# A mixture-of-experts kernel without its last stage: experts' rows weighted on GpSimd and added to the output by accumulating indirect transfers

### What does this kernel compute?

```python
x = x + _L0_xattn_ref(...)   # sliding-window attention
x = x + _L0_ffn_ref(...)     # recurrent block
x = x + _L1_xattn_ref(...)   # full cross attention
x = x + _L1_ffn_ref(...)     # mixture of experts, below
...
gates = jax.nn.softmax(xf @ Wg.T, axis=-1)
topw, topi = jax.lax.top_k(gates, K)              # K = 2
C = int(round(K * T * CAP_RATIO / E))             # 2150, E = 8, T = 8192
...
within = cnt < C                                  # rows over the limit are dropped
pos = jnp.where(within, cnt, C)
buf = jnp.zeros((E, C + 1, D), xf.dtype).at[e_ord, pos].add(x_disp)[:, :C]
h = jax.nn.gelu(jnp.einsum('ecd,edh->ech', buf, W1) + b1[:, None, :], approximate=False)
y = jnp.einsum('ech,ehd->ecd', h, W2) + b2[:, None, :]
y_ord = y[e_ord, jnp.minimum(pos, C - 1)] * within[:, None].astype(y.dtype)
y_tk = y_ord.reshape(K, T, D).transpose(1, 0, 2)
out = jnp.einsum('tk,tkd->td', cw, y_tk)          # cw: weights, 0 where dropped
```

### Which lines change?

`close_full` writes `x3` straight to the output. A row of `xbuf` gets two elements more: the number of its token and its weight. `route` loads each block of `xn3` twice, once for each of the two choices, VectorE writes token and weight behind each row, and GpSimd scatters rows of 258 elements. Empty rows are set to zero with the number of a row behind the real output (2,176 such rows are added to it). In `experts` GpSimd reads token and weight of each chunk, multiplies each finished tile of `y` by the weights, and adds its rows to the output by an indirect DMA with an add as its operation. Before the first scatter of an expert it waits for all scatters of the expert before. `ybuf`, its stores and the stage `combine` are gone.

```diff
@@ -33,6 +33,7 @@
 CAPACITY = int(round(TOPK * TOKENS * 1.05 / EXPERTS))
 SLOT_TILES = -(-CAPACITY // P)
 SLOTS = SLOT_TILES * P
+XROW = D + 2
 NO_SLOT = float(1 << 20)
 SPLIT_ROWS = 3 * HD
 HIGH_BITS = 0xFFFFF000
@@ -186,7 +187,9 @@
         bv0 = s.sb("bv0", [P, 2, D])
         cos, sin = s.sb("cos", [P, SQ]), s.sb("sin", [P, SQ])
         ident = s.sb("ident", [P, P])
-        zero = s.sb("zero", [P, 2048])
+        ZROWS = 8
+        zero = [s.sb(f"zero{i}", [P, ZROWS, XROW]) for i in range(2)]
+        dump = s.sb("dump", [P, EXPERTS * SLOTS // P])
         ones = s.sb("ones", [P, 64])
         mask = s.sb("mask", [BATCH, SK], I32)
         bias = s.sb("bias", [BATCH, SK])
@@ -279,7 +283,8 @@
         def _(pool):
             nc.gpsimd.memset(minus_half[:, :], -0.5).then_inc(half_set, 1)
             nc.gpsimd.memset(ones[:, :], 1.0).then_inc(ones_set, 1)
-            nc.gpsimd.memset(zero[:, :], 0.0).then_inc(zero_set, 1)
+            for t in zero:
+                nc.gpsimd.memset(t[:, :, :], 0.0).then_inc(zero_set, 1)
             pool.wait_ge(half_set, 1)
 
             def power(n):
@@ -287,8 +292,11 @@
                 nc.gpsimd.tensor_tensor(rstd[:, :], var_eps[:, :], minus_half[:, :], ALU.pow).then_inc(rstd_done, 1)
 
             def zero_rows(k):
-                rows = d["xbuf"].rearrange("(p r) f -> p (r f)", p=P)
-                pool.dma_start(rows[:, k * 2048:(k + 1) * 2048], zero[:, :]).then_inc(xbuf_zeroed, 16)
+                t, rows = zero[k % 2], slice(k * ZROWS, (k + 1) * ZROWS)
+                at_least(pool, xbuf_zeroed[k % 2], 16 * (k // 2))
+                nc.gpsimd.tensor_copy(t[:, :, D], dump[:, rows]).then_inc(dump_set, 1)
+                pool.wait_ge(dump_set, k + 1)
+                pool.dma_start(d["xbuf"].rearrange("(p r) f -> p r f", p=P)[:, rows, :], t[:, :, :]).then_inc(xbuf_zeroed[k % 2], 16)
 
             def add(n, u):
                 pool.wait_ge(read, job(f"R{u}b", n) + 1)
@@ -305,7 +313,7 @@
             pool.wait_ge(ones_set, 1)
             pool.dma_start(d["ones1"].rearrange("(p f) -> p f", p=P), ones[:, :]).then_inc(ones_out, 16)
             power(1)
-            ZEROS = EXPERTS * SLOTS * D // P // 2048
+            ZEROS = EXPERTS * SLOTS // P // ZROWS
             for n in range(BATCH):
                 add(n, 0)
                 if n > 0:
@@ -318,14 +326,16 @@
                 low(n, 0)
                 low(n, 1)
                 if n == 0:
-                    pool.wait_ge(zero_set, 1)
+                    pool.wait_ge(zero_set, 2)
+                    pool.wait_ge(dump_in, 16)
                 for k in range(n * ZEROS // BATCH, (n + 1) * ZEROS // BATCH):
                     zero_rows(k)
                 add(n, 2)
                 add(n, 3)
             low(BATCH - 1, 2)
             low(BATCH - 1, 3)
-            pool.wait_ge(xbuf_zeroed, 16 * ZEROS)
+            for i in range(2):
+                pool.wait_ge(xbuf_zeroed[i], 16 * ((ZEROS + 1 - i) // 2))
             pool.wait_ge(ones_out, 16)
 
         @block.scalar
@@ -1752,7 +1762,7 @@
 
 
 
-    names = ("attn1", "x2", "x3", "wo1", "bo1") if last else ("attn0", "x", "x1", "wo0", "bo0")
+    names = ("attn1", "x2", "out", "wo1", "bo1") if last else ("attn0", "x", "x1", "wo0", "bo0")
     dattn, dres, dx, wo_d, bo_d = (d[k] for k in names)
     dattn = dattn.rearrange("(b g) (h r) q -> b (g h) r q", g=NG, h=GROUP)
     BUFS = 4
@@ -1807,7 +1817,8 @@
 
             def store_x(n):
                 sp.wait_ge(o_read, 2 * n + 2)
-                sp.dma_start(dx[n].rearrange("(i p) f -> p i f", p=P), x[n % BUFS][:, :, :]).then_inc(x_out[n % BUFS], 16)
+                rows = dx[n * SQ:(n + 1) * SQ] if last else dx[n]
+                sp.dma_start(rows.rearrange("(i p) f -> p i f", p=P), x[n % BUFS][:, :, :]).then_inc(x_out[n % BUFS], 16)
                 if last:
                     sp.wait_ge(xn_done, n + 1)
                     sp.dma_start(d["xn3"][n].rearrange("(i p) f -> p i f", p=P), xn[n % 2][:, :, :]).then_inc(xn_out[n % 2], 16)
@@ -2246,18 +2257,18 @@
         expert = s.sb("expert", [P, TOPK, TILES])
         within = s.sb("within", [P, TOPK, TILES])
         weight = s.sb("weight", [P, TOPK, TILES])
-        weight_t = s.sb("weight_t", [P, TILES, TOPK])
         row = s.sb("row", [P, TOPK, TILES])
-        row_u = s.sb("row_u", [P, TILES, TOPK], U32)
         to = s.sb("to", [P, TOPK, TILES])
         to_u = s.sb("to_u", [P, TILES, TOPK], U32)
         before = s.sb("before", [P, P], BF16)
         ones16 = s.sb("ones16", [P, P], BF16)
         BUFS = 4
-        xn = [s.sb(f"xn{i}", [P, QT, D]) for i in range(BUFS)]
+        xn = [[s.sb(f"xn{k}{i}", [P, QT, XROW]) for i in range(BUFS)] for k in range(TOPK)]
+        tail = s.sb("tail", [P, TOPK, TILES, 2])
         const_in, step = s.sem("const_in"), s.sem("step")
+        tail_done = s.sem("tail_done")
         sub_done, exp_done, chosen_done, counted = (s.sem(k) for k in ("sub_done", "exp_done", "chosen_done", "counted"))
-        routed, stored = s.sem("routed"), s.sem("stored")
+        routed = s.sem("routed")
         xn_in, scattered = s.sems("xn_in", BUFS), s.sems("scattered", BUFS)
         block = ctx.enter_context(nc.Block())
 
@@ -2268,27 +2279,27 @@
             sp.dma_start(number[:, :, :].rearrange("p t e -> p (t e)"), d["expert_no"].partition_broadcast(P)).then_inc(const_in, 16)
             sp.dma_start(before[:, :], d["before"]).then_inc(const_in, 16)
             sp.dma_start(ones16[:, :], d["ones16"]).then_inc(const_in, 16)
+            for k in range(TOPK):
+                sp.dma_start(tail[:, k, :, :], d["tails"]).then_inc(const_in, 16)
 
             for n in range(BATCH):
-                k = n % BUFS
+                i = n % BUFS
                 if n >= BUFS:
-                    sp.wait_ge(scattered[k], 16 * QT * TOPK * (n // BUFS))
-                sp.dma_start(xn[k][:, :, :], d["xn3"][n].rearrange("(i p) f -> p i f", p=P)).then_inc(xn_in[k], 16)
-            sp.wait_ge(routed, 1)
-            sp.dma_start(d["rows"], row_u[:, :, :].rearrange("p t k -> p (t k)")).then_inc(stored, 16)
-            sp.dma_start(d["weights"], weight_t[:, :, :].rearrange("p t k -> p (t k)")).then_inc(stored, 16)
-            sp.wait_ge(stored, 32)
+                    sp.wait_ge(scattered[i], 16 * QT * TOPK * (n // BUFS))
+                for k in range(TOPK):
+                    sp.dma_start(xn[k][i][:, :, 0:D], d["xn3"][n].rearrange("(i p) f -> p i f", p=P)).then_inc(xn_in[i], 16)
 
         @block.gpsimd
         def _(pool):
             pool.wait_ge(routed, 1)
 
             for n in range(BATCH):
-                pool.wait_ge(xn_in[n % BUFS], 16 * (n // BUFS + 1))
+                pool.wait_ge(xn_in[n % BUFS], 16 * TOPK * (n // BUFS + 1))
+                pool.wait_ge(tail_done, n + 1)
                 for i in range(QT):
                     for k in range(TOPK):
                         pool.indirect_dma_start(d["xbuf"], bass.IndirectOffsetOnAxis(to_u[:, n * QT + i, k:k + 1], 0),
-                                                xn[n % BUFS][:, i, :], None, bounds_check=EXPERTS * SLOTS - 1,
+                                                xn[k][n % BUFS][:, i, :], None, bounds_check=EXPERTS * SLOTS - 1,
                                                 oob_is_err=False).then_inc(scattered[n % BUFS], 16)
             for i in range(BUFS):
                 pool.wait_ge(scattered[i], 16 * QT * TOPK * BATCH // BUFS)
@@ -2360,9 +2371,14 @@
             link(v.tensor_scalar(within[:, :, :], within[:, :, :], -NO_SLOT, NO_SLOT, ALU.mult, ALU.add))
             link(v.tensor_tensor(to[:, :, :], row[:, :, :], within[:, :, :], ALU.add))
             turned = "p k t -> p t k"
-            link(v.tensor_copy(row_u[:, :, :], row[:, :, :].rearrange(turned)))
-            link(v.tensor_copy(weight_t[:, :, :], weight[:, :, :].rearrange(turned)))
+            link(v.tensor_copy(tail[:, :, :, 1], weight[:, :, :]))
             v.tensor_copy(to_u[:, :, :], to[:, :, :].rearrange(turned)).then_inc(routed, 1)
+            for n in range(BATCH):
+                if n >= BUFS:
+                    dve.wait_ge(scattered[n % BUFS], 16 * QT * TOPK * (n // BUFS))
+                for k in range(TOPK):
+                    ins = v.tensor_copy(xn[k][n % BUFS][:, :, D:XROW], tail[:, k, n * QT:(n + 1) * QT, :])
+                ins.then_inc(tail_done, 1)
 
 
 def experts(nc, d):
@@ -2390,7 +2406,9 @@
         w_cut = [s.sb(f"w_cut{i}", [P, 512]) for i in range(2)]
         b1 = [s.sb(f"b1{i}", [P, HC]) for i in range(2)]
         b2 = [s.sb(f"b2{i}", [P, D]) for i in range(2)]
-        x = [s.sb(f"x{i}", [P, QT, D]) for i in range(2)]
+        x = [s.sb(f"x{i}", [P, QT, XROW]) for i in range(2)]
+        to_token = [s.sb(f"to_token{i}", [P, QT], U32) for i in range(2)]
+        weight = [s.sb(f"weight{i}", [P, QT]) for i in range(2)]
         x_cut = [s.sb(f"x_cut{kc}", [P, SQ]) for kc in range(KC)]
```

(103 more changed lines are left out.)

### What did one profiled run look like?

The page is one execution under the profiler, slowest core; times in us unless marked ns, Lnnn a source line. Parts: engine busy times, 40 slices in busy tenths (PEclk is TensorE's granted clock), DMA queues, the critical chain, the costliest instruction groups (busy, mean ns, idle before and its releaser), DMA issues. The chain is left out here.

```text
span 5563.0 us, 90361 instructions
## 1 busy us (share of the span) xinstructions
PE 4885.3 (88%) x28783; PEld 2797.5 (50%) x28784; DVE 3922.8 (71%) x7706; ACT 2689.4 (48%) x3563; POOL 951.8 (17%) x722
## 2 busy tenths in 40 slices
PE   8979988996799999999999999999979119999970
PEld 4546656783344444444444344444337118888860
DVE  7766756655588888887888788888848217777753
ACT  2335542222266767776776677777641004344430
POOL 5620002214400001010000101010003440000016
PEclk9989999998799999999999999999978559999985
DMA  7666644216723233333323332332316331121225
GB/s 226 214 181 162 164 132 117 77 57 189 199 58 70 53 74 72 66 50 63 71 53 73 73 60 48 70 73 42 53 48 193 120 123 61 57 85 54 64 81 187
DMA packets 340005, 544.40 MB, mean 98 GB/s; under 512 B 50785, under 2 KB 251968, under 8 KB 337393
## 3 DMA queue, kind: packets, MB, share of 16 engines
q1 hardware_dynamic: 321456, 487.62, 35.4%
q0 software_dynamic: 14768, 50.51, 2.6%
q10 hardware_dynamic: 3360, 0.98, 0.1%
HBM read 271.54 MB, written 187.80 MB: 83 GB/s over the span
## 5 line engine op out<-in xcount | busy, mean ns | idle before, releaser
L1175 DVE TENSOR_REDUCE full_peak<-full_item 128x1 f32<-128x512 f32 (+2 forms) x3392 | 2036.4, 655 | 462.9 <-PE full_item L1242 457.3
L1145 ACT ACTIVATE full_prob<-full_score 128x1024 f32<-128x1024 f32 (+1 forms) x1792 | 1650.1, 960 | 641.6 <-PE full_score L1253 635.5
L1242 PE MATMUL full_item<-full_kst,full_qst 49*128 49x512 f32 (+1 forms) x4096 | 1204.3, 406 | 35.8 <-DVE full_peak L1175 23.9
L1253 PE MATMUL full_score<-full_qst,full_kst 51*128 51x512 f32 (+1 forms) x3328 | 1109.8, 448 | 20.9 <-ACT full_prob L1145 11.9
L1253 PEld LDWEIGHTS full_score<-full_qst,full_kst 51*128 51x128 f32 (+1 forms) x3328 | 480.1, 183 | 934.3 <-ACT full_prob L1145 599.5
L1267 PE MATMUL full_value<-full_prob,full_vaug 128*17 128x512 f32 x6656 | 886.9, 605 | 0.8 <-ACT full_raw L1132 0.7
L1242 PEld LDWEIGHTS full_item<-full_kst,full_qst 49*128 49x128 f32 x4096 | 630.1, 189 | 180.1 <-DVE full_peak L1175 130.2
L2505 ACT ACTIVATE moe_h<-moe_hbank,moe_b 128x512 f32<-128x512 f32 (+1 forms) x320 | 199.6, 624 | 460.5 <-PE moe_hbank L2598 457.0
L2608 PE MATMUL moe_ybank<-moe_w_both,moe_h_high 128*128 128x512 f32 x1088 | 389.2, 400 | 0.0
L744 DVE TENSOR_REDUCE win_peak<-win_item 128x2 f32<-128x384 f32 x512 | 262.0, 553 | 123.9 <-PE win_item L784 117.2
L718 ACT ACTIVATE win_prob<-win_score 128x768 f32<-128x768 f32 x256 | 207.4, 811 | 266.6 <-PE win_score L798 222.5
(11 more groups left out here) (272 smaller groups left out, 6969.3 us busy)
## 6 DMA issues: line engine op xcount, KB each, us to landing
full_kst<-full_high SPq DMA_DIRECT2D x256, 200.1 KB
full_ctxT<-in_ctxT SPq DMA_DIRECT2D x16, 1601.0 KB, 8.8
full_kst<-full_low SPq DMA_DIRECT2D x128, 200.1 KB
win_qst<-scratch_q SPq DMA_DIRECT2D x384, 64.0 KB, 2.8
full_qst<-scratch_q SPq DMA_DIRECT2D x384, 64.0 KB
scratch_xbuf<-ctxp_zero POOLq DMA_DIRECT2D x17, 1024.0 KB, 8.1
scratch_attn<-win_raw SPq DMA_DIRECT2D x64, 256.0 KB, 2.1
scratch_q<-open_parts SPq DMA_DIRECT2D x64, 256.0 KB, 3.8
```

The source lines that it names most:

```text
L1145: nc.scalar.activation(prob[h][(s.par * PAIRS + t) % 2][0:rows, 0:banks, :], score[u % 2][0:rows, 0:banks, :], ACT.Exp, scale=SCALE).then_ ...
L1175: nc.vector.tensor_reduce(peak[s.par][:, hq:hq + len(qts), c], src, AX, ALU.max).then_inc(item_read, 1)
L1242: ins = nc.tensor.matmul(ps[:, at:at + z - a], qst[s.slot][rows, h // 2, qt * P:(qt + 1) * P].bitcast(F32R), kst[s.slot][rows, h // 2, a:z ...
L1253: ins = nc.tensor.matmul(score[u % 2][0:z - a, kt % 2, :], kst[s.slot][rows, h // 2, a:z].bitcast(F32R), qst[s.slot][rows, h // 2, :].bitc ...
```

### What were the times without the change?

| what | value |
|---|---|
| time, median of 3 runs | 5576.17 us (5572.05 to 5576.94) |
| span of the profiled execution | 5563.0 us |
| TensorE matmul busy | 4885.3 us, 88% |
| VectorE busy | 3922.8 us, 71% |
| ScalarE busy | 2689.4 us, 48% |
| GpSimd busy | 951.8 us, 17% |
| HBM read, written | 271.54 MB, 187.80 MB |

### What did the forecast say?

It took TensorE to bound the experts stage (775 of 780 us) and GpSimd's chain of gathers the last stage. The terms -170 + 4 + 5 = -161 us gave 5,415 us, range 5,398 to 5,455.

### What happened to the run time?

Faster: a run takes 3.0% less time than it did.

The changed kernel takes 5406.36 us (median of four runs, 5405.13 to 5409.27) against 5576.32 us of the kernel before: 170 us less, a ratio of 0.9698 (95% interval 0.9685 to 0.9712). The profiled execution of the changed kernel has a span of 5407.4 us.

A forecast was written before the change was run, and what follows sets the result against it.

The forecast's parts named there:

- the forecast's first step: End of kernel: last stage's 178 us removed, about 8 us of weighting, issue, landing and closing barrier added, net -170 us.
- The sum it gave: Whole kernel: -170 us at the end, +4 in experts, +5 in route, together -161 us.
- What GpSimd pays for a tile: Experts: weighting about 0.6 us, issue 1.0 us; at about 2 us each, 136 make 270 of 780 idle us, expected hidden.
- The loss where VectorE and GpSimd meet, 4 us: Experts: GpSimd's added weightings and scatters expected hidden, with some 4 us lost where the two engines meet.
- Route, 5 us: Route, bound by 128 scatters in 163 us: second load of each block and rows of 1,032 bytes cost 5 us more.
- the 26 us that rows of odd length might have cost: Route, a less far off way to slower: each scatter stretched by 0.2 us, taking 26 us of the gain.
- about 200: Route: second load and longer rows raise traffic from 139 to about 200 GB/s, a rate the last stage moved.
- 9 us charged to experts and route: Added costs in the sum: 4 us in experts where VectorE and GpSimd meet, 5 us in route.
- The forecast's way to slower: Experts: accumulating scatters at 10.2 us, one after another, need 1,387 us against 780; kernel about 6,010 us; slower overall 0.07.

### Why was the prediction right, and which of its terms missed?

**The main cause.** The kernel is 170 us shorter because its last stage, 178 us in which TensorE and ScalarE had nothing to do, is gone, and what replaces it runs in GpSimd's idle time beside a full TensorE. Leaving the stage out with nothing in its place took the kernel from 5576.1 to 5396.9 us, 179 us less, so what the change put in its place costs 9.5 us in all. This was the forecast's first step, 178 us out and about 8 us in; the trace has 178.1 and 9.2 us from the last result tile to the end. The sum it gave, 161 us less, is 9 short of the measured 170 (161 to 176 by the interval).

**What GpSimd pays for a tile was sized too low.** The forecast had about 2 us: 0.6 for the weighting, from a larger addition by size, and 1.0 for the issue, from plain scatters. In the changed kernel they are 1.48 and 1.61 us at the median, and 0.87 us pass between the two. The timeline of GpSimd has one tile each 3.44 us, as the next weighting starts 0.5 us before the issue ends:

```profile
5385.12 1.48 POOL L2523 TENSOR_SCALAR moe_y<-moe_y,moe_weight 128x256 f32<-128x256 f32 x1
5387.47 1.58 POOL L2527 DMA_INDIRECT out<-moe_y,moe_to_token  x1 [0.87 <-POOL moe_y L2523]
5388.56 1.47 POOL L2523 TENSOR_SCALAR moe_y<-moe_y,moe_weight 128x256 f32<-128x256 f32 x1
5390.90 1.67 POOL L2527 DMA_INDIRECT out<-moe_y,moe_to_token  x1 [0.87 <-DVE moe_y L2613]
```

And before it goes on to the next chunk of four tiles, GpSimd waits for the landing of the scatter that it issued last, for which the forecast had no term. The tiles view of the copy by which GpSimd reads a chunk's token numbers has these waits, in us and times:

```profile
DMA out<-moe_y,moe_to_token: 112.6, 37
```

So GpSimd is slower than the tiles of one chunk, which come each 2.8 us, and catches up while TensorE does the next hidden layer; over the stage a tile comes each 5.96 us (17 of an expert in 101.4 us). It cost nothing in the sum, but the margin is thinner than the forecast said: with one more weighting of each tile, about 1.2 us, the kernel took 5422 us, and with weighting and addition doubled 5722 us, more than before the change.

**The loss where VectorE and GpSimd meet, 4 us, didn't appear in the time.** The meeting did. The lines view of VectorE in experts has its two steps on the hidden layer before the change:

```profile
L2547 DVE TENSOR_TENSOR moe_h_low<-moe_h,moe_h_cut 128x512 fp32r<-128x512 f32 (+1 forms) x305 | 187.2, 614 | 10.5
L2544 DVE TENSOR_SCALAR moe_h_cut<-moe_h 128x512 uint32<-128x512 uint32 (+1 forms) x305 | 117.8, 386 | 71.4 <-ACT moe_h L2505 68.3
```

and after it:

```profile
L2604 DVE TENSOR_TENSOR moe_h_low<-moe_h,moe_h_cut 128x512 fp32r<-128x512 f32 (+1 forms) x304 | 195.9, 644 | 10.5
L2601 DVE TENSOR_SCALAR moe_h_cut<-moe_h 128x512 uint32<-128x512 uint32 (+1 forms) x304 | 129.0, 424 | 56.6 <-ACT moe_h L2562 50.3 <-issue 4.5
```

VectorE's busy time rose by 23 us, and its idle time took it up; from the first product with W1 to the last tile the stage took 815.6 us where it had taken 817.5. The two steps grew with the amount of GpSimd's work beside them: with plain writes (304 us of GpSimd in the 780) they took 410 and 632 ns, in the changed kernel (384 us) 424 and 644, with one more weighting (525 us) 469 and 672. VectorE's addition of a result tile, which has one input in the bank that TensorE wrote, stayed at 424 ns throughout. The Trainium skill, "SBUF — State Buffer", section "Who interferes with whom", says that VectorE and GpSimd share a pair of ports that one of them locks, for a tensor_scalar in a two-port mode and for a tensor_tensor with two inputs in SBUF against a GpSimd instruction that reads SBUF. The trace agrees in this, that both kinds grew, by 38 and 30 ns in the mean; which lock held which one no run here shows.

**Route, 5 us, cost about 0.6.** Its 128 scatters of longer rows take 162.6 us, as before, so the 26 us that rows of odd length might have cost didn't come either. The first scatter follows the last work of the stage before by 1.1 us more, and from it to the first product with W1 0.5 us less pass. The second load of each block went to DMA engines that had room: their share rose from 0.42 to 0.58, at 182 GB/s where the forecast had about 200.

**The first stage wasn't in the sum at all, and costs 6 us.** The forecast went over experts, route and the end, and left out the 17 small copies by which GpSimd numbers the empty rows. In that stage GpSimd is in the loop that sets the pass, so 0.19 us of copy and 0.30 us of waiting for it made each of twelve passes 0.50 us longer, and the stage ended 6.0 us later. With the carrying of token and weight added to the kernel before, the stage ended 5.4 us later; with those copies taken out again, 0.5 us. The misses nearly cancel: of 9 us charged to experts and route 0.6 was paid, and 6 us were paid in a stage that wasn't charged. With the terms as measured the sum is about -164 us, and the other 6 us of the measured 170 lie within the interval of the runs and aren't placed. That the forecast of 5415 us came within 9 us of 5406 is luck in that part.

**The forecast's way to slower didn't happen.** It took each accumulation for as long as the slowest landing, 10.2 us, one after another. A landing is released 4.15 us after its issue began at the median of 37 waits, 8.8 at most, and the scatters of a chunk are issued one each 3.44 us without waiting for one another. With plain writes in place of the accumulations the kernel took 5403.4 us, 3 us less, within what its runs vary. An accumulation does cost more, three times the packets and 3.1 times the DMA engines' time, but that was 19.5% of them in a stage that left over two thirds of them idle (a share of 0.32 in all). The Trainium skill, "DMA: Bandwidth & Descriptors", section "Rules for kernel authors", says that an accumulating DMA reads its destination and writes it later, with nothing to hold the bytes in between, and that one must wait for the earlier DMA's semaphore. The kernel does so for all scatters before each new expert. In six of the seven places the trace has GpSimd waiting for 5.8 to 7.6 us there, hidden as well; the addition isn't what makes it long, as with plain writes it is 5.4 to 7.8 us in the same six. An addition lost without the wait no run here shows.

### What carries over to other kernels?

A stage that only combines results is worth its whole length (178 us here, 9 us of end in its place) if its work can go to an engine that idles beside a full one. Price that work by the engine's whole turn for one item, waits between dependent steps and for landings included, and compare it with the pace within a burst and over the stage: 3.44 us against 2.8 and 5.96 us was hidden here, and about 1.2 us more cost 16 us. Go through the small hunks in early stages too: half a microsecond in each of twelve passes of a loop that GpSimd helped to close cost 6 us.

### What did the runs show of the hardware?

An indirect DMA of 128 rows of 1,024 bytes takes GpSimd 1.61 us to issue with an addition and 1.05 us without, and the operation of GpSimd right behind it goes from 0.94 to 1.48 us. In the DMA engines the addition makes three packets of one (18,864 and 6,329 in the same stretch) and 3.1 times the time. A GpSimd instruction that waited for a landing went on 2.5 us after the issue's end with the addition and 1.65 us without (medians of 37 waits each). Rows of 1,032 bytes were scattered as fast as rows of 1,024 (0.97 us an issue, one each 1.28 us). A dependent step on GpSimd starts 0.20 us after the one that it waits for when it is another tensor operation, and 0.87 us after it when it is the issue of an indirect DMA. Beside GpSimd's work VectorE's steps with all operands in SBUF took longer, 424 ns where they had taken 386 and 644 where they had taken 614 in the mean, while one with an input in TensorE's bank stayed at 424.
